# A feed-forward with a convolution: the taps of two of four chunks moved from TensorE to ScalarE and VectorE

## The chip, the core and the metric

One core of one Trainium2 chip runs the whole program in one launch. The metric is the device time of one execution in microseconds; a profiled execution also has a span, which is what the trace covers.

## The reference, cut to what matters

Two transformer layers follow each other on x of shape (8, 256, 128): cross-attention and a feed-forward, then cross-attention with a mask and a mixture of experts. The change is in the first feed-forward:

```python
h = bit_linear(x, w1)                  # quantised x @ w1.T, 128 -> 512
h = depthwise_conv1d(h.transpose(0, 2, 1), conv_w, conv_b)   # 3 taps along the 256 tokens, zero padding
h = jax.nn.silu(h.transpose(0, 2, 1))
return bit_linear(h, w2)               # quantise each row of h, @ w2.T, 512 -> 128
```

The convolution is per hidden unit: y[t] = w[0] h[t-1] + w[1] h[t] + w[2] h[t+1] + b. Since the hidden units lie on partitions here, the three weights are one scalar per partition each.

## The kernel before, in words

The program is written by hand, engine by engine, and ordered by semaphores only; each engine runs its list in order. The 512 hidden units are four chunks of 128 (FC = 4), the eight batches of 256 tokens go through a pipeline of steps.

Before the feed-forward, GpSimd multiplies the ternary first weight by each of the three taps (L849 to L852, `w1_taps`, 12 products of 128x128), TensorE transposes them (`ffn_weight_transposes`, L1657) and ScalarE copies them into `w1T[tap, chunk]` (`ffn_weight_copies`, L945). `ffn_hidden` (L1643) then makes the convolution a part of the product: for each chunk three matmuls into one PSUM tile, the middle tap over all 256 tokens (L1651), the left tap from tokens 0..254 into 1..255 (L1652), the right tap from 1..255 into 0..254 (L1653). An fp32 matmul shows as two records. A batch's four chunks take two PSUM banks (`hidden_ps`, L398); two batches alternate (r = 0, 1). A batch has two halves, chunks 0 and 1 and chunks 2 and 3, and `h_ps` counts halves.

The rest of one batch: ScalarE applies silu with the convolution's bias (`ffn_silu`, L891, into the single buffer `f_act`); TensorE transposes the four chunks into rows (`act_transposes`, L1935, banks 4 and 5); VectorE takes each row's absolute maximum and the factors (`quant_scale`, L1451, L1455 to L1465); ScalarE scales and rounds (`rounding`, L1114, L1118); VectorE clips (`quant_clip`, L1467, L1471 and L1475); TensorE transposes back (`int_transposes`, L1943, L1951); ScalarE copies (`int_copy`, L1121, L1125); TensorE multiplies by the second weight (`output`, L1954, L1960); VectorE adds to the residual and takes the layer norm's statistics (`residual`, L1477, L1481); GpSimd finishes the norm and adds the next layer's output bias (`ln_power` and `ln_apply`, L436 to L452, the last being L451); TensorE and ScalarE bring the normed tokens back to columns (`tokens`, L1964; `xT_copy`, L1128, L1130).

In one step b, TensorE does int_transposes(b-1), ffn_hidden(b+2), output(b-1), tokens(b-2), act_transposes(b+1). ScalarE does ffn_silu(b+1), int_copy(b-1), rounding(b), xT_copy(b-2). VectorE does keep_factors(b-1) (L1449), quant_scale(b), quant_clip(b), residual(b-1). Steps 0 to 4 come from `ffn_steps` (L390); the last three are written out with the start of the second layer's attention among them. After step 5 VectorE makes `low_parts(1, 0)` (L1273, L1278), the last piece that the next attention's first operands need before SyncE sends them through DRAM and back (`parts_store`, `stack_loads`); its first `scores` (L1639) follow, then transposes of the experts' weights (L1589) and `masked_max` on VectorE (L1268).

The stage begins inside the end of the first attention: the products of batch 0 (L1745), the transposes of attention's last output (L1842, L1850), half the products of batch 1, the projection (L1857), and on VectorE the last residual, layer norm and its factors (`residual_stats`, `ln_apply`, `quant_factors`) before the first quant_scale.

Of the kernel before, what the change touches and what calls it, by code (L numbers as in the profile page):

```python
# [74 lines left out]
def build(nc, inp, out):  # L75
# [9 lines left out]
    EC = EH // P  # L85
    GT = 4
# [15 lines left out]
    with ExitStack() as ctx:  # L102
# [143 lines left out]
        f_round = probs[:, 1, 0:2, :, :].rearrange("p j k q -> p (j k q)").rearrange("p (i h) -> p i h", i=NT)  # L246
        f_int = sb("f_int", [P, NT, FF], BF16)
# [29 lines left out]
        bias_ready, bo_ps, bo_new = sem("bias_ready"), sem("bo_ps"), sem("bo_new")  # L277
        x_biased = sem("x_biased")
        wT_ps, wT_sb = sem("wT_ps"), sem("wT_sb")
        f_stat, f_mean, f_tern = sem("f_stat"), sem("f_mean"), sem("f_tern")  # L280
# [51 lines left out]
        h_ps, h_act = sem("h_ps"), sem("h_act")  # L332
        g_ps, g_stat, g_round, g_int = sem("g_ps"), sem("g_stat"), sem("g_round"), sem("g_int")
# [469 lines left out]
        def _(eng):  # L803
# [44 lines left out]
            eng.wait_ge(f_tern, 8)  # L848
            for k in range(3):  # L849
                for c in range(FC):  # L850
                    last = eng.tensor_scalar(w1_taps[:, k, c, :], ffn_raw[:, 0, c, :], conv_w[:, c, k:k + 1], None, ALU.mult)
            last.then_inc(f_tern, 1)  # L852

            def add_output_bias():

                eng.wait_ge(ln_pre.xn, 3)
                eng.wait_ge(bo_new, 2)
# [87 lines left out]
        def ffn_weight_copies(eng, k):  # L945
            eng.wait_ge(wT_ps, k + 2)
            bank = (BANK_X + BANK_O)[k]
            if k < 3:
                dst = w1T[:, k, :, :].rearrange("p c h -> p (c h)")
# [35 lines left out]
        def attention_scalar(eng, l, part, between={}):  # L985
# [3 lines left out]
            def body(b, r):  # L989
                for n in range(H):  # L990
# [122 lines left out]
        def ffn_scalar(eng):  # L1113
# [31 lines left out]
            ffn_silu(eng, NB - 2, 0)  # L1145
            int_copy(NB - 4)
            context_copy(eng, a, 0, BANKS_HEAD[0])
            rounding(NB - 3)
            eng.wait_ge(a.qk_ps, 1)
# [3 lines left out]
            ffn_silu(eng, NB - 1, 1)  # L1153
            int_copy(NB - 3)
            rounding(NB - 2)
            xT_copy(NB - 4)
# [126 lines left out]
        def attention_vector(eng, l, part, between={}):  # L1283
# [3 lines left out]
            def body(b, r):  # L1287
                for n in range(H):
# [154 lines left out]
        def ffn_vector(eng):  # L1443
# [42 lines left out]
            def step(b, r):  # L1486
                if exists(b - 1):
                    keep_factors(b - 1)
                if exists(b):
                    quant_scale(b)  # L1490
                if exists(b):
                    quant_clip(b)
# [25 lines left out]
        def _(eng):  # L1518
# [36 lines left out]
            eng.wait_ge(f_mean, 1)  # L1555
# [12 lines left out]
            eng.wait_ge(bo_ps, 2)  # L1568
# [563 lines left out]
```

## Time and profile before

| | us |
|---|---|
| median of 3 runs | 563.39 (557.45 to 567.11) |
| the profiled execution's own time | 562.17 |
| its span | 560.4 |
| busy in it: TensorE | 476.8 (85%) |
| VectorE | 338.8 (60%) |
| ScalarE | 310.4 (55%) |
| GpSimd | 222.9 (40%) |
| L1651 to L1653, each 64 pairs of records | from 183.8 to 238.3 of the span |

Busy time of TensorE is that of its matmuls, whose ends are modelled; several records that overlap are merged in a timeline, so that a row "x2" gives the start of the first and the time to the end of the second. The feed-forward stage is about 184 to 262 of the span; the last part of it is shared with the second attention's start.

### The profile page before, as it was taken

The numbers are of one execution on the slowest core, as the hardware profiler recorded it, in microseconds if no ns is written. First come the engines' busy times: TensorE is split into PE (matmuls) and PEld (weight loads), VectorE is DVE, ScalarE is ACT, GpSimd is POOL, SyncE is SP. The second block draws the span as 40 slices with busy tenths as digits, with TensorE's granted clock in tenths as the row PEclk, the third lists the DMA queues.
The fourth block names the chain that finished last, engine by engine and source line by source line (L and its number), as shares of the span: only waits on it lengthen the run. The fifth ranks groups of instructions, "written<-read, shape, count | busy, mean of one in ns | idle before, by whom it ended". The sixth has DMA issues, their size and how long they took to land.

```text
span 560.4 us, 12414 instructions
## 1 busy us (share of the span) xinstructions
PE 476.8 (85%) x3906; PEld 394.6 (70%) x3906; DVE 338.8 (60%) x1238; ACT 310.4 (55%) x676; POOL 222.9 (40%) x456
## 2 busy tenths in 40 slices
PE   3389898999998899958899999998999897499970
PEld 1277666776765788947877777776777597489970
DVE  6777677877782157677677787786868243022203
ACT  3137666777766445655866755665556563155540
POOL 7963322122313124445000125345254467745550
PEclk9989999999999999977999999999999998699995
DMA  6613333333407970034533333332210201322107
GB/s 177 191 43 110 90 115 105 111 92 95 125 3 303 424 235 2 10 119 136 172 120 97 92 106 118 103 111 83 92 55 8 74 20 34 91 66 70 49 15 225
DMA packets 52266, 60.05 MB, mean 107 GB/s; under 512 B 7633, under 2 KB 43354, under 8 KB 50928
## 3 DMA queue, kind: packets, MB, share of 16 engines
q1 hardware_dynamic: 46672, 52.73, 30.1%
q0 software_dynamic: 2272, 4.24, 2.3%
q10 hardware_dynamic: 3264, 2.36, 1.4%
q8 instruction: 30, 0.49, 0.4%
q14 instruction: 28, 0.23, 0.1%
HBM read 30.01 MB, written 29.23 MB: 106 GB/s over the span
## 4 chain that ended last, share of the span: by engine, by line
PE 51%; DVE 5%; DMA 4%; issue 3%; another core or an unknown queue 3%; ACT 2%; POOL 1%; DVEq 0%; SPq 0%; POOLq 0%
PE ps L1690 6%; PE ps L1639 6%; PE ps L1730 6%; PE ps L1733 5%; PE ps L1879 5%; PE ps L1889 5%; PE ps L1651 3%; PE ps L1653 2%; PE ps L1652 2%; ACT probs L996 1%; PE ps L1624 1%; DMA k_blocks<-y_dram 1%; PE ps L1940 1%; PE ps L1857 1%
## 5 line engine op out<-in xcount | busy, mean ns | idle before, releaser
L996 ACT ACTIVATE probs<-ps 128x512 f32<-128x512 f32 x256 | 147.4, 597 | 79.4 <-PE ps L1733 73.7
L1639 PE MATMUL ps<-k_blocks,q_stacks 128*128 128x256 f32 x512 | 118.5, 315 | 12.5 <-DMA k_blocks<-k_dram 6.6
L1268 DVE CUSTOM_DVE_ANT_0 ps<-ps,mask_q 128x256 f32<-128x256 f32 x256 | 102.5, 452 | 36.4 <-PE ps L1639 35.4
L1733 PE MATMUL ps<-q_stacks,k_blocks 128*128 128x256 f32 x512 | 105.3, 289 | 0.9 <-DMA q_stacks<-maxT 0.8
L1733 PEld LDWEIGHTS ps<-q_stacks,k_blocks 128*128 128x128 f32 x512 | 86.8, 189 | 20.8 <-issue 10.8
L1292 DVE TENSOR_REDUCE row_max<-ps 128x2 f32<-128x512 f32 x128 | 84.3, 687 | 27.5 <-PE ps L1639 26.2
L1639 PEld LDWEIGHTS ps<-k_blocks,q_stacks 128*128 128x128 f32 x512 | 80.2, 195 | 18.6 <-DMA k_blocks<-k_dram 5.3
L1690 PE MATMUL ps<-probs,v_aug 128*32 128x256 f32 x1024 | 68.5, 385 | 5.5 <-ACT probs L996 3.7
L796 POOL TENSOR_SCALAR max_split<-row_max 128x16 fp32r<-128x16 f32 x32 | 6.5, 204 | 156.7 <-issue 66.7
L1730 PE MATMUL ps<-mask_k,neg_mask_eye 128*128 128x512 f32 x128 | 54.5, 426 | 0.6 <-ACT experts L902 0.5
L741 POOL DMA_INDIRECT y_dram<-x_ring x39 | 40.8, 1046 | 28.4 <-ACT x_ring L1078 20.3
L1879 PE MATMUL ps<-m_xT,m_w 128*128 128x128 f32 x312 | 43.7, 285 | 5.6 <-ACT m_xT L1065 3.3
L1414 DVE COPY m_w<-experts 128x512 f32 x39 | 16.4, 436 | 52.9 <-PE ps L1879 34.8
L1690 PEld LDWEIGHTS ps<-probs,v_aug 128*32 128x32 f32 x1024 | 27.5, 109 | 25.3 <-ACT probs L996 6.2
L1879 PEld LDWEIGHTS ps<-m_xT,m_w 128*128 128x128 f32 x312 | 39.6, 199 | 6.8 <-issue 5.2
L1889 PE MATMUL ps<-experts,m_h 128*128 x312 | 43.6, 286 | 0.7 <-issue 0.7
L1889 PEld LDWEIGHTS ps<-experts,m_h 128*128 128x128 f32 x312 | 40.2, 201 | 1.0 <-issue 0.9
L732 POOL DMA_INDIRECT slots_dram<-rows,r_slot x32 | 32.5, 1016 | 15.2 <-issue 8.6
L438 POOL TENSOR_SCALAR ln_ve<-ln_mv 128x2 f32<-128x2 f32 x24 | 5.8, 240 | 81.5 <-DVE ln_mv L433 81.5
L1268 DVE DVE_READ_ACCUMULATOR2_ANT row_max<- 128x1 f32 x256 | 36.1, 141 | 0.0
L1730 PEld LDWEIGHTS ps<-mask_k,neg_mask_eye 128*128 128x128 f32 x128 | 24.0, 188 | 13.8 <-issue 12.5
L1065 ACT ACTIVATE m_xT<-ps 128x128 f32<-128x128 f32 x39 | 10.8, 277 | 36.8 <-PE ps L1870 26.2
(221 smaller groups left out, 828.3 us busy)
## 6 DMA issues: line engine op xcount, KB each, us to landing
slots_dram<-x_ring SPq DMA_DIRECT2D x1, 10400.0 KB, 28.8
q_stacks<-q_dram SPq DMA_DIRECT2D x32, 256.0 KB
q_dram<-qk_parts SPq DMA_DIRECT2D x16, 384.0 KB, 3.7
k_dram<-qk_parts SPq DMA_DIRECT2D x16, 384.0 KB, 4.0
k_blocks<-k_dram SPq DMA_DIRECT2D x128, 48.0 KB
x_ring<-slots_dram SPq DMA_DIRECT2D x39, 65.0 KB
ctx_in<-ctx SPq DMA_DIRECT2D x16, 128.0 KB, 2.2
mask_in<-mask_Bx1xSxS_ik SPq DMA_DIRECT2D x8, 256.0 KB, 2.8
```

What stands on the lines that cost most here:

```text
L732: eng.indirect_dma_start(out=slots_dram[:, :], out_offset=bass.IndirectOffsetOnAxis(ap=r_slot[:, k, i:i + 1], axis=0), in_=rows[:, r, k, i ...
L741: eng.indirect_dma_start(out=y_dram[:, :], out_offset=bass.IndirectOffsetOnAxis(ap=x_ring[:, slot, D:D + 1].bitcast(U32), axis=0), in_=x_r ...
L996: eng.activation(probs[:, n // HPS % 2, n % HPS, :, :].rearrange("p k q -> p (k q)"), ps[:, head_bank(BANKS_T, n)[0], :], ACT.Exp).then_in ...
L1268: last = eng.tensor_tensor_reduce(out=scored, in0=scored, in1=mask_q[t % 2][:, i, :], scale=1.0, scalar=-3.0e38, op0=ALU.add, op1=ALU.max, ...
L1292: eng.tensor_reduce(row_max[:, :, n], ps[:, head_bank(BANKS_S, n)[0], :].rearrange("p (i k) -> p i k", i=NT), AX.X, ALU.max).then_inc(a.s_ ...
L1639: mm = eng.matmul(ps[:, bank, i * S:(i + 1) * S], q_stack[r][:, st, i * P:(i + 1) * P], k_blocks[r][:, st, j, :], start=True, stop=True)
L1651: eng.matmul(h[:, :], w1T[:, 1, c, :], x, start=True, stop=False)
L1690: mm = eng.matmul(ps[j * HR:(j + 1) * HR, bank, 0:S], v_aug[r][:, k, first:first + HR], probs[:, st % 2, j, k, :], start=(odd == 0 and k = ...
L1730: eng.matmul(ps[:, bank, :], neg_mask_eye[:, :], mask_k[r][:, :, :].rearrange("p i k -> p (i k)"), start=True, stop=False)
L1733: mm = eng.matmul(ps[:, bank, k * S:(k + 1) * S], k_blocks[r][:, st, j, k * P:(k + 1) * P], q_stack[r][:, st, :], start=(l == 0), stop=(l ...
L1879: mm = eng.matmul(ps[:, BANK_W[j % 2], c * P:(c + 1) * P], m_w[:, j % WR, c * P:(c + 1) * P], m_xT[:, j % 2, :], start=True, stop=True)
L1889: mm = eng.matmul(ps[:, BANK_Y[j % 2], 0:D], m_h[:, j % 2, c, :], experts[:, bass.ds(weight_at[j] + (EC + c) * P, D)], start=(c == 0), sto ...
```

## The change

With TAPPED = 2, chunks 0 and 1 stay as they are. For chunks 2 and 3 GpSimd copies the weight untouched, TensorE makes the middle product alone (with plain weights), ScalarE writes the product times the middle tap into `conv_out` (`conv_middle`), and VectorE adds the left and the right neighbour times their taps in place (`conv_sides`: two instructions, a wait for both, two more). `ffn_silu` is split: half 0 reads PSUM as before, half 1 reads `conv_out` after `conv_sides`. In ScalarE's step the order is now conv_middle(b+1), silu half 0 of b+1, int_copy(b-1), rounding(b), silu half 1 of b+1, xT_copy(b-2). In VectorE's step conv_sides(b+1) stands between quant_scale(b) and quant_clip(b). `h_act` now counts two per batch. `conv_out` lies in the end of the experts' buffer, unused until later. A few pairs of semaphores are merged (bo_ps and bo_new, f_mean and f_stat), with the same waits.

```diff
@@ GpSimd, weights
+            eng.tensor_copy(w1_taps[:, 1, TAPPED:FC, :], ffn_raw[:, 0, TAPPED:FC, :])
             for k in range(3):
-                for c in range(FC):
+                for c in range(TAPPED):
@@ ScalarE and VectorE
+        def conv_middle(eng, b, r):
+            eng.wait_ge(h_ps, b * 2 + 2)
+            if after(b, 1):
+                eng.wait_ge(h_act, 2 * (b - 1))
+            eng.activation(conv_out[:, r, 0, :], hidden_ps(r, 2), ACT.Copy, scale=conv_w[:, 2, 1:2])
+            eng.activation(conv_out[:, r, 1, :], hidden_ps(r, 3), ACT.Copy, scale=conv_w[:, 3, 1:2]).then_inc(h_mid, 1)
+        def conv_sides(eng, b, r):
+            eng.wait_ge(h_mid, b + 1)
+            chunks = (2, 3)
+            for c in chunks:
+                out, h = conv_out[:, r, c - 2, :], hidden_ps(r, c)
+                last = eng.scalar_tensor_tensor(out=out[:, 1:S], in0=h[:, 0:S - 1], scalar=conv_w[:, c, 0:1], in1=out[:, 1:S],
+                                                op0=ALU.mult, op1=ALU.add)
+            last.then_inc(h_conv, 1)
+            eng.wait_ge(h_conv, b * 2 + 1)
...
+            last.then_inc(h_conv, 1)
-        def ffn_silu(eng, b, r):
+        def ffn_silu(eng, b, r, half):
             if after(b, 0):
                 eng.wait_ge(g_ps, b * NT)
-            for c in range(FC):
-                eng.wait_ge(h_ps, b * 2 + c // 2 + 1)
-                last = eng.activation(f_act[:, c, :], hidden_ps(r, c), ACT.Silu, bias=conv_b[:, c:c + 1])
+            if half == 0:
+                eng.wait_ge(h_ps, b * 2 + 1)
+                for c in range(TAPPED):
+                    last = eng.activation(f_act[:, c, :], hidden_ps(r, c), ACT.Silu, bias=conv_b[:, c:c + 1])
+            else:
+                eng.wait_ge(h_conv, b * 2 + 2)
+                for c in range(TAPPED, FC):
+                    last = eng.activation(f_act[:, c, :], conv_out[:, r, c - TAPPED, :], ACT.Silu, bias=conv_b[:, c:c + 1])
             last.then_inc(h_act, 1)
@@ ScalarE, in the end of the first attention
                     if l == 0 and isinstance(b, int) and b == NB and n == 5:
                         eng.wait_ge(a.pv, NB * 4 - 1)
-                        ffn_silu(eng, 0, 0)
+                        conv_middle(eng, 0, 0)
+                        ffn_silu(eng, 0, 0, 0)
+                    if l == 0 and isinstance(b, int) and b == NB and n == 10:
+                        ffn_silu(eng, 0, 0, 1)
@@ ScalarE, one step
                 if exists(b + 1):
-                    ffn_silu(eng, b + 1, 1 - r)
+                    conv_middle(eng, b + 1, 1 - r)
+                    ffn_silu(eng, b + 1, 1 - r, 0)
                 if exists(b - 1):
                     int_copy(b - 1)
                 if exists(b):
                     rounding(b)
+                if exists(b + 1):
+                    ffn_silu(eng, b + 1, 1 - r, 1)
@@ VectorE, in the end of the first attention, and one step
+                    if l == 0 and isinstance(b, int) and b == NB and n == 6:
+                        conv_sides(eng, 0, 0)
...
+                quant_scale(b)
+                if exists(b + 1):
+                    conv_sides(eng, b + 1, 1 - r)
+                quant_clip(b)
@@ TensorE, ffn_hidden
-                eng.matmul(h[:, :], w1T[:, 1, c, :], x, start=True, stop=False)
...
+                if c >= TAPPED:
+                    mm = eng.matmul(h[:, :], w1T[:, 1, c, :], x, start=True, stop=True)
+                else:
...
@@ TensorE, ffn_weight_transposes
-                for c in range(FC):
+                for c in range(TAPPED if k in (0, 2) else FC):
```

## Rows read from the trace of the kernel before

**Rows 1.** Busy time in windows: us, then PE, PEld, DVE, ACT, POOL, clock, DMA.

```profile
40.00:60.00 20.00, 17.09 (x149) 13.45 (x147) 13.86 (x22) 13.46 (x28) 7.01 (x8) 1.00 0.35 108
...
218.48:225.69 7.21, 7.21 (x53) 6.50 (x51) 5.18 (x16) 4.08 (x10) 3.30 (x5) 1.00 0.01 2
...
241.00:251.00 10.00, 4.28 (x35) 3.43 (x36) 7.92 (x28) 6.24 (x13) 5.81 (x9) 0.75 0.45 139
```

**Rows 2.** Chain that ended last, 150 to 300: start, us, what.

```profile
241.78 0.48 DVE qk_parts L1278
...
250.81 0.79 PE ps L1639 x2
```

**Rows 3.** Timeline of TensorE: start, us, line, shapes, how many.

```profile
219.39 0.59 PE L1653 MATMUL ps<-xnT_all,w1T 128*128 128x255 f32 x2
219.82 0.59 PE L1651 MATMUL ps<-xnT_all,w1T 128*128 128x256 f32 x2
...
224.37 1.04 PE L1940 MATMUL ps<-ident,probs 128*128 128x128 f32 x8
```

**Rows 4.** Timeline of VectorE over one step; brackets hold idle time and releaser.

```profile
218.69 0.14 DVE L1449 COPY fa_last<-fa 128x2 f32<-128x2 f32 x1
...
220.34 0.23 DVE L1465 TENSOR_SCALAR fa<-fa,wq_stat 128x2 f32<-128x2 f32 x1
221.38 1.44 DVE L1471 TENSOR_SCALAR probs<-probs 128x512 f32<-128x512 f32 x2 [0.81 <-ACT probs L1118]
...
224.35 0.61 DVE L1481 SCALAR_TENSOR_TENSOR x_res<-ps,fa_last,x_res 128x128 f32<-128x128 f32 x2 [0.85 <-PE ps L1960]
...
225.90 0.14 DVE L1449 COPY fa_last<-fa 128x2 f32<-128x2 f32 x1
```

**Rows 5.** Timeline of VectorE from low_parts to the clip of batch 6.

```profile
241.41 0.45 DVE L1278 SCALAR_TENSOR_TENSOR qk_parts<-ps,bq,qk_parts 128x256 fp32r<-128x256 f32 x1
241.78 0.47 DVE L1278 SCALAR_TENSOR_TENSOR qk_parts<-ps,bk,qk_parts 128x256 fp32r<-128x256 f32 x1
242.17 0.16 DVE L1449 COPY fa_last<-fa 128x2 f32<-128x2 f32 x1
242.24 1.28 DVE L1455 TENSOR_REDUCE fa<-ps 128x1 f32<-128x512 f32 x2
...
244.83 1.01 DVE L1471 TENSOR_SCALAR probs<-probs 128x512 f32<-128x512 f32 x2 [0.75 <-ACT probs L1118]
...
246.42 0.60 DVE L1481 SCALAR_TENSOR_TENSOR x_res<-ps,fa_last,x_res 128x128 f32<-128x128 f32 x2
```

**Rows 6.** Timeline of TensorE, VectorE and ScalarE at the stage's start.

```profile
189.12 0.60 PE L1842 MATMUL ps<-ident,o_raw 128*128 128x128 f32 x4
...
193.44 0.61 PE L1857 MATMUL ps<-wo,o_normT 128*128 128x128 f32 x4
...
198.18 1.27 DVE L1455 TENSOR_REDUCE fa<-ps 128x1 f32<-128x512 f32 x2
...
186.78 1.28 ACT L896 ACT_TABLE_LOAD   x1 [2.41 <-PE ps L1653]
```

**Rows 7.** Timeline of ScalarE, one step.

```profile
224.57 0.38 ACT L1130 ACTIVATE xnT_all<-ps 128x256 f32<-128x256 f32 x1 [2.65 <-PE ps L479]
225.44 1.57 ACT L896 ACTIVATE probs<-ps,conv_b 128x256 f32<-128x256 f32 x4 [0.49 <-PE ps L1940]
```

**Rows 8.** Timeline of GpSimd, and of TensorE at the program's start.

```profile
221.76 0.77 POOL L451 TENSOR_TENSOR x_res<-x_res,bo 128x256 f32<-128x256 f32 x1
...
30.51 6.98 POOL L851 TENSOR_SCALAR probs<-raw,conv_w 128x128 f32<-128x128 f32 x12
...
38.05 0.60 PE L1667 MATMUL ps<-ident,probs 128*128 128x128 f32 x4
```

**Rows 9.** Timeline of VectorE and TensorE at the next attention's first maximum.

```profile
253.45 0.14 DVE L1268 DVE_READ_ACCUMULATOR2_ANT row_max<- 128x1 f32 x1
...
254.26 0.78 PE L1639 MATMUL ps<-k_blocks,q_stacks 128*128 128x256 f32 x2
```

More of the change, by code:

```diff
@@ L85, in build @@
     EC = EH // P
+    TAPPED = 2
     GT = 4
@@ L246, in build @@
         f_round = probs[:, 1, 0:2, :, :].rearrange("p j k q -> p (j k q)").rearrange("p (i h) -> p i h", i=NT)
+        conv_out = experts[:, E * EW - 4 * S:].rearrange("p (r c t) -> p r c t", r=2, c=2)
+        conv_in = experts[:, E * EW - 6 * S:E * EW - 4 * S].rearrange("p (r t) -> p r t", r=2)
         f_int = sb("f_int", [P, NT, FF], BF16)
@@ L332, in build @@
         h_ps, h_act = sem("h_ps"), sem("h_act")
+        h_mid, h_conv = sem("h_mid"), sem("h_conv")
         g_ps, g_stat, g_round, g_int = sem("g_ps"), sem("g_stat"), sem("g_round"), sem("g_int")
@@ L889, in _ @@
             moe_gpsimd(eng)
-        def ffn_silu(eng, b, r):
+        def conv_middle(eng, b, r):
[13 more added lines that the diff above has]
+            eng.wait_ge(h_conv, b * 2 + 1)
+            for c in chunks:
+                out, h = conv_out[:, r, c - 2, :], hidden_ps(r, c)
+                last = eng.scalar_tensor_tensor(out=out[:, 0:S - 1], in0=h[:, 1:S], scalar=conv_w[:, c, 2:3], in1=out[:, 0:S - 1],
+                                                op0=ALU.mult, op1=ALU.add)
+            last.then_inc(h_conv, 1)
+        def ffn_silu(eng, b, r, half):
             if after(b, 0):
                 eng.wait_ge(g_ps, b * NT)
-            for c in range(FC):
-                eng.wait_ge(h_ps, b * 2 + c // 2 + 1)
-                last = eng.activation(f_act[:, c, :], hidden_ps(r, c), ACT.Silu, bias=conv_b[:, c:c + 1])
+            if half == 0:
[6 more added lines that the diff above has]
+                    last = eng.activation(f_act[:, c, :], conv_out[:, r, c - TAPPED, :], ACT.Silu, bias=conv_b[:, c:c + 1])
             last.then_inc(h_act, 1)
@@ L1143, in ffn_scalar @@
             ffn_steps(eng, step, {1: lambda: attention_scalar(eng, 0, "tail")})
-            ffn_silu(eng, NB - 2, 0)
+            conv_middle(eng, NB - 2, 0)
+            ffn_silu(eng, NB - 2, 0, 0)
             int_copy(NB - 4)
@@ L1148, in ffn_scalar @@
             rounding(NB - 3)
+            ffn_silu(eng, NB - 2, 0, 1)
             eng.wait_ge(a.qk_ps, 1)
@@ L1151, in ffn_scalar @@
             xT_copy(NB - 5)
-            ffn_silu(eng, NB - 1, 1)
+            conv_middle(eng, NB - 1, 1)
+            ffn_silu(eng, NB - 1, 1, 0)
             int_copy(NB - 3)
             rounding(NB - 2)
+            ffn_silu(eng, NB - 1, 1, 1)
             xT_copy(NB - 4)
@@ L1488, in step @@
                     keep_factors(b - 1)
[L1489 to L1492, printed above, removed]
+                quant_scale(b)
+                if exists(b + 1):
+                    conv_sides(eng, b + 1, 1 - r)
+                quant_clip(b)
                 if exists(b - 1):
@@ L1582, in expert_transposes @@
             if u == 0:
-                eng.wait_ge(h_act, NB)
+                eng.wait_ge(h_act, 2 * NB)
             elif u < 3:
@@ L1646, in ffn_hidden @@
             if after(b, 1):
-                eng.wait_ge(h_act, b - 1)
+                eng.wait_ge(h_act, 2 * (b - 1))
             x = one(xnT_all, b)
@@ L1650, in ffn_hidden @@
                 h = hidden_ps(r, c)
-                eng.matmul(h[:, :], w1T[:, 1, c, :], x, start=True, stop=False)
-                eng.matmul(h[:, 1:S], w1T[:, 0, c, :], x[:, 0:S - 1], start=False, stop=False)
-                mm = eng.matmul(h[:, 0:S - 1], w1T[:, 2, c, :], x[:, 1:S], start=False, stop=True)
+                if c >= TAPPED:
+                    mm = eng.matmul(h[:, :], w1T[:, 1, c, :], x, start=True, stop=True)
+                else:
+                    eng.matmul(h[:, :], w1T[:, 1, c, :], x, start=True, stop=False)
+                    eng.matmul(h[:, 1:S], w1T[:, 0, c, :], x[:, 0:S - 1], start=False, stop=False)
+                    mm = eng.matmul(h[:, 0:S - 1], w1T[:, 2, c, :], x[:, 1:S], start=False, stop=True)
                 if c % 2 == 1:
@@ L1661, in ffn_weight_transposes @@
                 eng.wait_ge(ffn_loaded, 5 * DMA)
-                eng.wait_ge(bo_new, 2)
+                eng.wait_ge(bo_sum, 4)
             bank = (BANK_X + BANK_O)[k]
@@ L1935, in act_transposes @@
             def act_transposes(b):
-                eng.wait_ge(h_act, b + 1)
+                eng.wait_ge(h_act, 2 * (b + 1))
                 for i in range(NT):
@@ L1991, in ffn_tensor @@
             eng.wait_ge(a.ctx_in, DMA)
-            eng.wait_ge(h_act, NB - 1)
+            eng.wait_ge(h_act, 2 * (NB - 2) + 1)
             context_transposes(eng, a, BANKS_HEAD[0])
@@ L2012, in ffn_tensor @@
             eng.wait_ge(a.ctx_in, 2 * DMA)
-            eng.wait_ge(h_act, NB)
+            eng.wait_ge(h_act, 2 * (NB - 1) + 1)
             context_transposes(eng, a, BANKS_HEAD[1])
@@ L2084, in _ @@
             eng.wait_ge(f_stat, 2)
-            eng.matmul(ps[:, BANKS_PRE["mean"], 0:2], mean_ones[:, :], wq_stat[:, 0:2], start=True, stop=True).then_inc(f_mean, 1)
+            eng.matmul(ps[:, BANKS_PRE["mean"], 0:2], mean_ones[:, :], wq_stat[:, 0:2], start=True, stop=True).then_inc(f_stat, 1)
             eng.wait_ge(ln_pre.xn, 2)
@@ L2099, in _ @@
                 eng.matmul(ps[:, BANKS_PRE["bo"], l * D:(l + 1) * D], bv_wide[:, l, :], wo[l][:, :],
-                           start=True, stop=True).then_inc(bo_ps, 1)
+                           start=True, stop=True).then_inc(bo_sum, 1)
             eng.wait_ge(ln_pre.xs, 5)
```

14 lines of the change are left out of this document (7 added, 7 removed).

## The prediction

> **What bounds the kernel now.** I read the page first, then the busy time in windows over the feed-forward stage, then the chain of waits through it, and last the timelines of single engines for one step. In the windows the reader is to see that TensorE is the only full engine of the stage: in a step from 218.48 to 225.69 it is busy 7.21 of 7.21 us, VectorE 5.18, ScalarE 4.08, at a granted clock of 1.00, the level of 2.4 GHz [rows 1]. The chain of waits says the same: it lies on TensorE's lines 1651 to 1653, 1940, 1951 and 1960 without a break, leaves TensorE only at VectorE's `low_parts` of the next attention (241.78), goes through DRAM and comes back with the first scores at 250.81 [rows 2]. So what the stage is worth is read from when that `low_parts` and the batch-6 scale behind it run (242.24 [rows 5]).
>
> **TensorE: what goes.** One tap of one chunk is a pair of records, and the next pair starts 0.43 us later (219.39 to 219.82 [rows 3]). Two taps of two chunks go: 4 x 0.43 = 1.72 us a batch, 13.8 us over eight. The step of 7.21 us (218.69 to 225.90, from one keeping of the factors to the next [rows 4]) would be 5.49 us if TensorE stayed the bound. It does not, by the next paragraph.
>
> **VectorE: what comes.** Its step before is 7.21 us with two idle stretches, 0.81 (for the rounding) and 0.85 (for the output product) [rows 4]. Its pieces: factors kept and `quant_scale` 218.69 to 220.57, less 0.08 by which a following instruction starts ahead of an end, 1.80; `quant_clip` 1.59 where nothing stretches it (244.83, where two of L1471 take 1.01, to the residual's start at 246.42 [rows 5]); `residual` 1.55 (224.35 to 225.90 [rows 4]). New are four scalar_tensor_tensor of 128x255, PSUM and SBUF in, SBUF out. The nearest row is L1278 of `low_parts`, the same instruction with 128x256: 0.45 us, the next one 0.37 later, the one behind the pair 0.39 after the second's start [rows 5]. Two pairs with a full wait between them: 0.37 + 0.47 + 0.03 + 0.37 + 0.39 = 1.63. Sum: 1.80 + 1.63 + 1.59 + 1.55 = 6.57 us with no idle time at all. So VectorE, not TensorE, is the next bound, and the step falls from 7.21 to 6.57 and not to 5.49.
>
> One thing can lengthen it. Where GpSimd's last instruction of the layer norm (L451, 221.76) ran together with the clip, two L1471 took 1.44 [rows 4, 8] against 1.01 [rows 5], 0.43 more. In the new order the clip starts 1.80 + 1.63 = 3.4 us behind the step's start, and L451 starts 3.1 us behind it (218.69 to 221.76 [rows 4, 8]): it may hit or miss. So the step is 6.57 to 7.00; I take the middle, 6.79, since both rows are as near. The Trainium skill, page "SBUF — State Buffer", section "Who interferes with whom", says that VectorE and GpSimd share one pair of ports as an exclusive lock, that tensor_scalar in a two-port mode wants it and an instruction with at most one SBUF input does not; by it the clip may be stretched and the new instructions may not be, which is the 6.57 to 7.00; on the clip the trace agrees, 1.44 against 1.01, and on the new ones no row of before can show it. Were the new ones stretched as well, two of them by 0.43 each, the step would be 7.86.
>
> Bounds for the four together: below, two L1481 of half the width take 0.61 (224.35 [rows 4]), so 1.2; above, each at its full 0.47 and two stretched by 0.43, 2.74. I take 1.63, the same instruction at the same width.
>
> **ScalarE and the new waits.** Two copies of 128x256 out of PSUM come in ahead of the silu; L1130 is such a copy, 0.38 us [rows 7], the pair 0.66. ScalarE idles 2.65 + 0.49 us a step [rows 7], so they are hidden; without that cover they would cost 0.66 a step. The second silu pair now stands behind the rounding; its wait for `conv_sides` has the xnT copy and the next step's copies queued behind it; TensorE's act_transposes wait for that silu, and VectorE's next scale for those. That ring, from rows: half of the transposes 0.52 (224.37 [rows 3]), scale 1.80, the four 1.71 to their end, a silu pair 0.85 (half of four in 1.57 [rows 7], and an end), hand-overs 0.1, 4.98 us, shorter than 6.57: it leaves TensorE idle ahead of act_transposes, 6.79 - 5.49 = 1.3 us a step, and costs VectorE nothing. VectorE's own new wait, for the copies, has the clip queued behind it, but the copies run over 3 us ahead of it.
>
> **The start of the stage.** The products of batch 0 end 1.72 earlier, so the last transposes of attention (189.12 [rows 6]) and all that hangs on them, norm, projection, residual, layer norm and its factors, come 1.72 earlier, and VectorE reaches `quant_scale(0)` at 198.18 - 1.72 = 196.46. ScalarE's first silu of the stage now has the two copies and the wait for both halves ahead of its table load of 1.28 [rows 6]; what is queued behind is the copy that the projection wants, ready at 187.4 + 0.66 + 1.28 + 0.85 + 0.38 = 190.6, and the projection is not due before 193.44 - 1.72 = 191.7 [rows 6]. From 196.46 VectorE runs through: step 0 without residual 1.88 + 1.63 + 1.59 = 5.10 (its scale took 0.08 more at 198.18), then five steps of 6.79 and `low_parts` 0.76: 196.46 + 5.10 + 33.95 + 0.76 = 236.27 in place of 242.24 [rows 5]. Gain 5.97, at 6.57 a step 7.07, at 7.00 a step 4.92.
>
> **Behind it.** The way through DRAM takes its 8.5 us as before [rows 2], from an earlier start; it is under no load from this change. VectorE has one more `conv_sides` (batch 7) ahead of the first masked maximum, 1.63 less the 0.75 idle at 244.83 [rows 5]: 0.88 later against the scores. TensorE needs that maximum (ended 253.59) for the third scores, which it reaches 0.67 later (254.26 [rows 9]): 0.2 us lost. The rest, experts' transposes and loads, is triggered by these and moves along. At the program's start GpSimd makes 6 products and one copy in place of 12 products in 6.98 us [rows 8]; nobody waits for it before and nobody will; TensorE has four transposes fewer, four of which took 0.60 [rows 8], between maxima of VectorE: I take 0.2 gained, 0 to 0.4.
>
> **Sum.** 5.97 - 0.2 + 0.2 = 6.0 us. The profiled execution took 562.17 us (span 560.4 and 1.8 around it), 1.2 below the median of 563.39. From 562.17 it is 556.2; from the median 557.4, which is what I forecast.
>
> **Rivals.**
> TensorE stays the bound, VectorE's work fits in its gaps: 13.8 us less, 549.6. For it only that the chain before lies on TensorE; against it the sum of VectorE's own rows, 4.94 without any new work, which leaves 0.55 for four instructions of 0.37.
> No gain: the four instructions are dearer or stretched (2.3 us or more in place of 1.63), the step is 7.2, and only the start's 1.7 is left, 0 to 1.7 in all: 561.7 to 563.4. For it: the upper bound 2.74 holds it; and VectorE at 0.88 more ahead of the masked maximum can give back what is left. Against it: L1278.
> Slower: TensorE's clock falls, since the step now has 1.3 us of idle time in 6.79. Then 5.49 us of work becomes 10.98 at the level of 1.2 GHz, 3.77 more than before in each of five steps, less the start's 1.7: 17 us, 580. It decides from a granted mean of 0.73 down (5.49 / 0.73 = 7.5 = 7.21 + 1.7 / 5). For it: 0.75 from 241 to 251, where TensorE was busy 4.28 of 10 us. Against it: from 40 to 60 it was busy 17.09 of 20 us, with gaps, and had 1.00 [rows 1]; the new step, 5.49 of 6.79, looks more like that stretch. The Trainium skill, page "TensorE: Matmul & The Clock Gate", section "What's actually happening", calls the lower level the state that only activity lifts; by that rule a stage that loses work on TensorE is the one at risk, and the row from 40 to 60 speaks against it here.
>
> **How the numbers follow.** Chances: the forecast 0.70, no gain 0.19, TensorE stays the bound 0.06, slower by the clock 0.05. The forecast's own range is 556.3 (6.57 a step) to 558.5 (7.00). Single runs of the kernel before lie from 557.45 to 567.11, 4 to 6 us from their median, and a median of few runs may be 3 us off; with the case of no gain on the one side and part of the other on the other side that gives 552 to 564. The bound of 2%, about what a measurement of this kernel can tell from no change, is 552.1 and 574.7. Faster by more: the 0.06, and a little of the forecast by scatter, 0.08. Slower by more: 0.04, most of the clock's case. Within: 0.88.
>
> **What would show it.** VectorE has next to no idle time from its first scale of the stage to `low_parts`, its step is 6.6 to 7.0 us, and the new instructions take 0.37 to 0.47 each. TensorE waits about 1.3 us a step ahead of line 1940's transposes, for a silu, at a granted clock of 1.00. The batch-6 scale starts near 236. The clip shows 1.0 or 1.44 for two of L1471, which tells the two ends apart. The first scores of the next attention come 6 us earlier, and the end as well. I am wrong if VectorE still idles in the steps (TensorE or ScalarE sets them), if the clock is below 1.00 between 200 and 235, or if the gain at the first scores is not there at the end.

## The result, and the profile after

The changed kernel takes 559.10 us (median of 22 runs) against 562.04 us of the kernel before (22 runs). The ratio is 0.9953, with an interval of [0.9932, 0.9975]: 2.6 us less (1.4 to 3.8), below the 2% that count as a difference. The forecast was 6.0 us less. One of the 22 runs of the changed kernel took 617.34 us, at a granted clock of 0.748, and isn't in the ratio. The profiled execution took 560.85 us, span 559.1.

The windows of the changed kernel: three steps, the stage, and the stretch behind it (columns as in [rows 1]):

```profile
208.70:215.26 6.56, 5.50 (x43) 4.78 (x42) 6.17 (x22) 4.75 (x12) 3.26 (x5) 1.00 0.01 5
215.26:222.01 6.75, 5.91 (x45) 5.14 (x44) 6.27 (x23) 5.18 (x13) 3.25 (x5) 1.00 0.01 2
222.01:228.57 6.56, 5.52 (x43) 4.80 (x42) 6.17 (x23) 4.78 (x12) 3.25 (x5) 1.00 0.00 1
200.00:235.00 35.00, 30.88 (x227) 26.83 (x228) 31.99 (x100) 26.49 (x60) 13.75 (x21) 1.00 0.19 59
241.00:251.00 10.00, 6.90 (x41) 6.19 (x40) 6.84 (x26) 3.60 (x7) 3.29 (x5) 0.50 0.32 93
```

A step is 6.56 to 6.75 us in place of 7.21. TensorE, full before, is busy 5.5 of 6.56 at a granted clock of 1.00. VectorE's busy time is 6.17, and its timeline shows that the rest is no waiting: no row carries a bracket.

```profile
208.70 0.14 DVE L1495 COPY fa_last<-fa 128x2 f32<-128x2 f32 x1
208.75 1.28 DVE L1501 TENSOR_REDUCE fa<-ps 128x1 f32<-128x512 f32 x2
...
210.35 0.24 DVE L1511 TENSOR_SCALAR fa<-fa,wq_stat 128x2 f32<-128x2 f32 x1
210.50 0.86 DVE L910 SCALAR_TENSOR_TENSOR experts<-ps,conv_w,experts 128x255 f32<-128x255 f32 x2
211.39 0.87 DVE L916 SCALAR_TENSOR_TENSOR experts<-ps,conv_w,experts 128x255 f32<-128x255 f32 x2
212.18 0.95 DVE L1517 TENSOR_SCALAR probs<-probs 128x512 f32<-128x512 f32 x2
213.05 0.75 DVE L1521 TENSOR_SCALAR f_int<-probs 128x512 bf16<-128x512 f32 x2
213.72 0.60 DVE L1527 SCALAR_TENSOR_TENSOR x_res<-ps,fa_last,x_res 128x128 f32<-128x128 f32 x2
...
215.26 0.14 DVE L1495 COPY fa_last<-fa 128x2 f32<-128x2 f32 x1
```

Against [rows 4], the two idle stretches are gone and the four new instructions stand in their place, 1.68 us from the first one to the clip (210.50 to 212.18). TensorE now waits for the second silu, ahead of the transposes of each step; its timeline, one row a step:

```profile
213.32 1.09 PE L1989 MATMUL ps<-ident,probs 128*128 128x128 f32 x8 [1.06 <-ACT probs L930]
219.87 1.09 PE L1989 MATMUL ps<-ident,probs 128*128 128x128 f32 x8 [0.84 <-ACT probs L930]
226.62 1.09 PE L1989 MATMUL ps<-ident,probs 128*128 128x128 f32 x8 [1.04 <-ACT probs L930]
```

In these steps it went as forecast. The chain of waits behind the stage, from `low_parts` to the first scores (start, us, what), shows the first loss:

```profile
235.56 0.49 DVE qk_parts L1322
...
236.72 3.94 DMA k_dram<-qk_parts
...
242.47 3.96 DMA k_blocks<-k_dram
...
246.47 0.80 PE ps L1685 x2
```

`low_parts` is 6.2 us earlier than in [rows 2, 5] (235.56 against 241.78 for its second half), the scores only 4.3 (246.47 against 250.81). The way through DRAM, with the same DMAs, took 1.9 us longer. More goes in the last batch of attention 1, whose code wasn't touched. Timelines of GpSimd and ScalarE there, changed kernel:

```profile
425.00 1.10 POOL L736 DMA_INDIRECT slots_dram<-rows,r_slot  x1 [0.91 <-POOL r_slot L724]
426.41 0.97 POOL L736 DMA_INDIRECT slots_dram<-rows,r_slot  x1 [0.30 <-issue]
...
426.15 0.60 ACT L1030 ACTIVATE probs<-ps 128x512 f32<-128x512 f32 x1 [0.27 <-issue]
430.90 0.60 ACT L1030 ACTIVATE probs<-ps 128x512 f32<-128x512 f32 x1 [4.15 <-remote]
```

and in the kernel before:

```profile
431.82 1.11 POOL L732 DMA_INDIRECT slots_dram<-rows,r_slot  x1 [0.90 <-POOL r_slot L720]
433.23 0.97 POOL L732 DMA_INDIRECT slots_dram<-rows,r_slot  x1 [0.30 <-issue]
...
432.71 0.60 ACT L996 ACTIVATE probs<-ps 128x512 f32<-128x512 f32 x1 [0.27 <-PE ps L1733]
435.37 1.30 ACT L996 ACTIVATE probs<-ps 128x512 f32<-128x512 f32 x2 [2.06 <-PE ps L1733]
```

At the same exponential ScalarE stands still for 4.15 us, 2.1 more than before, and the profile names no releaser in the kernel ("remote").

### The profile page after: what moved, and what is told of

It reads as the page before. It is cut to its first block, busy times and chain, and to the rows that moved or that the text cites. A ratio compares the mean times of both kernels' runs of the same rounds, so it can differ in the third digit from the quotient of the medians.

```text
span 559.1 us, 12334 instructions
## 1 busy us (share of the span) xinstructions
PE 467.4 (84%) x3838; PEld 384.8 (69%) x3838; DVE 349.8 (63%) x1270; ACT 316.0 (57%) x692; POOL 219.1 (39%) x451
## 4 chain that ended last, share of the span: by engine, by line
PE 43%; DVE 9%; issue 6%; ACT 4%; DMA 4%; SPq 2%; POOL 2%; another core or an unknown queue 1%; POOLq 0%; DVEq 0%; ACTq 0%
PE ps L1739 6%; PE ps L1779 5%; PE ps L1928 5%; PE ps L1685 5%; PE ps L1938 5%; PE ps L1782 5%; ACT probs L1030 2%; PE ps L1670 1%; DMA k_blocks<-y_dram 1%; SPq L536 1%; DVE ps L1312 1%; PE ps L1906 1%; DVE qk_parts L1322 1%; DMA m_w<-L_ffn_fc_w 1%; PE ps L1822 1%
## 5 line engine op out<-in xcount | busy, mean ns | idle before, releaser
L1685 PE MATMUL ps<-k_blocks,q_stacks 128*128 128x256 f32 x512 | 119.8, 318 | 10.4 <-DMA k_blocks<-k_dram 4.3
L1685 PEld LDWEIGHTS ps<-k_blocks,q_stacks 128*128 128x128 f32 x512 | 81.4, 198 | 16.7 <-DVE row_max L1336 4.8
L1102 ACT ACTIVATE m_xT<-ps 128x128 f32<-128x128 f32 x39 | 10.8, 277 | 41.8 <-PE ps L1919 25.9
```

The costliest lines, as they stand in the source:

```text
L1685: mm = eng.matmul(ps[:, bank, i * S:(i + 1) * S], q_stack[r][:, st, i * P:(i + 1) * P], k_blocks[r][:, st, j, :], start=True, stop=True)
```

## The experiments

All profiles of this study go into one table first; each column is the distance between two starts in the timelines. A: attention 0, first to last of its scores. B: first product of the stage to first scale. C: first scale to batch-6 scale. D: batch-6 scale to first scores of attention 1. E: in attention 1, from the fifth rank sum (line 1825 before, 1874 after) to the sixth. F: fifth rank sum to GpSimd's first scatter behind it. G: ScalarE's idle time at the exponential shown above.

| profile | A | B | C | D | E | F | G |
|---|---|---|---|---|---|---|---|
| before | 136.26 | 14.33 | 44.06 | 8.57 | 17.95 | 5.01 | 2.06 |
| b_again | 136.44 | 14.32 | 44.07 | 8.56 | 18.48 | 5.00 | 2.10 |
| pad_before | 137.29 | 14.33 | 44.06 | 8.64 | 17.95 | 5.00 | 2.15 |
| clip1_before | 136.04 | 14.33 | 44.06 | 8.73 | 20.81 | 4.66 | 4.19 |
| after | 134.62 | 12.61 | 40.35 | 10.45 | 20.67 | 4.67 | 4.15 |
| a_again | 137.87 | 12.61 | 40.38 | 10.59 | 20.68 | 4.68 | 4.25 |
| pad_pe | 141.24 | 12.61 | 40.70 | 9.91 | 20.59 | 4.67 | 4.22 |
| pad_act | 134.76 | 12.61 | 41.02 | 8.54 | 19.29 | 4.68 | 4.15 |
| tapped3 | 135.74 | 13.47 | 39.51 | 9.18 | 19.39 | 4.66 | 4.25 |
| clip1_after | 136.49 | 12.61 | 39.09 | 8.58 | 20.78 | 4.68 | 4.27 |
| twice | 135.40 | 12.60 | 50.54 | 8.97 | 20.37 | 4.67 | 4.18 |
| late_scatter | 135.56 | 12.60 | 41.00 | 8.59 | 18.50 | 5.04 | 2.21 |
| clip1_late | 138.37 | 12.61 | 37.45 | 8.63 | 18.02 | 5.04 | 2.20 |
| clip1_late_2 | 138.70 | 12.60 | 37.47 | 10.42 | 20.04 | 5.04 | 2.22 |

**Both kernels once more (b_again, a_again), no edit.**

> The kernel before once more, unchanged, for the scatter of its profile. In its first profile the batch-6 scale started at 242.24, the low parts ended at 242.26 and the first scores came 8.55 us later (250.81), and the MoE layers' up products of the first late tiles started at 476.90, 487.57, 492.13, 494.10, 496.59. Theory chance (the way through DRAM and the MoE hand-over differ from one execution to the next): the 8.55 moves by 1 us or more, or the gaps between those up products (10.7, 4.6, 2.0, 2.5) move by 1 us or more. Theory change (both are set by the order of the program): all of these repeat within 0.4 us, relative to the scale.

> The changed kernel once more, unchanged. In its first profile the batch-6 scale started at 236.02, the low parts ended at 236.04 and the first scores came 10.43 us later (246.47); up products 472.68, 482.31, 489.40, 493.16, 495.41 (gaps 9.6, 7.1, 3.8, 2.3). Both theories: VectorE's step 6.5 to 6.8 us with no idle time, scale at 235.5 to 237. Theory chance: the 10.43 falls to 8.5 to 9.5, and the gaps change by 1 us or more, so the end's gain over the kernel before lies anywhere from 1 to 6 us in a single profile. Theory change: 10.0 to 10.8 and the same gaps again, the time 1 to 3 us below the kernel before in every round.

B and C repeat within 0.03 us in each kernel, D within 0.15, G within 0.1; so these differences are no scatter of a single execution, as far as two profiles of each can tell. A does scatter, 134.62 and 137.87 for the same code ahead of the change, and so does the MoE hand-over, the gaps between the experts' products (10.7 and 4.6 in the first profile of the kernel before, 14.4 and 3.8 in the second). The second profile of the changed kernel spans 563.4 us and the first one 559.1; 2.6 us of this are already there at the batch-6 scale (238.60 against 236.02), ahead of all that is compared here. Its ten runs give a ratio of 0.9955 [0.9924, 0.9986], the same gain again. By these two pairs the hand-over is chance, and the way through DRAM and the late batch belong to the change; for the way through DRAM the later runs take this back.

**One chunk instead of two (tapped3).**

```diff
-    TAPPED = 2
+    TAPPED = 3
-            chunks = (2, 3)
+            chunks = (3,)
```

> Three chunks keep their taps on TensorE, one is given to ScalarE and VectorE. Theory VectorE is the bound of the changed kernel: its step here is 1.80 + two instructions that wait for one another, 0.9, + 1.59 + 1.55 = 5.85 us, below TensorE's 7.21 - 0.86 = 6.35, so the bound goes back to TensorE: step 6.3 to 6.4, TensorE without idle time again, VectorE idle 0.5 a step, batch-6 scale at 235.5 to 237 (the start 0.86 later than in the changed kernel, five steps of 0.2 less), time 557 to 560 as the changed kernel's. Rival, the ring of silu, transposes and scale sets the changed kernel's step (a wait, not VectorE's work): the ring is only some 0.8 us shorter here and TensorE still idles before the transposes; step below 6.3 or, if the ring stays, 6.5 to 6.8.

```profile
215.10:221.40 6.30, 6.30 (x48) 5.69 (x47) 5.81 (x21) 4.53 (x11) 3.65 (x5) 1.00 0.01 3
221.40:227.66 6.26, 6.26 (x47) 5.67 (x46) 5.87 (x20) 4.49 (x11) 3.29 (x5) 1.00 0.00 1
```

These windows of two steps show TensorE full again, 6.30 of 6.30, at about the 6.35 that one chunk leaves it, and the time is the same as with two chunks: 0.9944 [0.9915, 0.9973]. The rival, by which TensorE still idles ahead of the transposes, falls. Of VectorE's expected 0.5 us idle time nothing is seen either: the second part of its clip took 1.29 us in the first of these steps instead of 0.75, and the first part 1.43 in the other. With both engines full, this run doesn't tell which of them sets the step.

**The clip in one instruction, in both kernels (clip1_after, clip1_before).**

```diff
-                    eng.tensor_scalar(f_round[:, i, :], f_round[:, i, :], ROUND, 127.0, ALU.subtract,
+                    eng.tensor_scalar(f_int[:, i, :], f_round[:, i, :], ROUND, 127.0, ALU.subtract,
                                       ALU.min).then_inc(g_int, 1)
-                for i in range(NT):
-                    eng.wait_ge(g_int, b * 2 * NT + i + 1)
-                    eng.tensor_scalar(f_int[:, i, :], f_round[:, i, :], -128.0, None, ALU.max).then_inc(g_int, 1)
```

> The changed kernel with the clip in one instruction for each half instead of two (subtract and min, written straight to the int tile; the lower bound of -128 is never reached, as the factors scale to 127). Theory VectorE is the bound: a pair of L1521, 0.75 with its waits, goes out of each step: 6.56 becomes 5.8, still VectorE without idle time (TensorE would do 5.49), batch-6 scale 6 x 0.75 = 4.5 us earlier, at 231.5. Rival, the ring or TensorE sets the step: 6.2 or more. For the end: if a gain in this stage reaches the end, 554 to 555.5 us against 559.1 of the changed kernel; if what comes later (the way through DRAM, the MoE hand-over) swallows it, 557.5 or more.

> The kernel before with the clip in one instruction for each half (as in the run of the changed kernel with one clip, where the step fell from 6.56 to 5.9). Theory TensorE is the bound of the kernel before: VectorE's 0.75 us less a step are idle time more, the step stays 7.2 (7.15 to 7.25), the batch-6 scale starts 44.06 behind the first one as in both profiles of before (within 0.8, since a clip that is done earlier can only bring the int transposes forward in the first and last step), time within 1 us of before. Rival (VectorE or the ring over it sets the step of before as well): step 6.5 to 6.9, time 2 to 4 us less.

One step in windows, first of the changed kernel with one clip:

```profile
216.39:222.28 5.89, 5.70 (x46) 4.96 (x44) 5.50 (x20) 5.00 (x12) 3.26 (x5) 1.00 0.00 0
```

then of the kernel before with one clip:

```profile
218.26:225.47 7.21, 7.21 (x51) 6.50 (x51) 4.51 (x16) 4.08 (x11) 3.30 (x5) 1.00 0.01 2
```

The same 0.67 us taken from VectorE shortens the step by 0.67 with the change and by nothing without it (7.21, VectorE busy 4.51 of it). This pair tells the bounds apart most plainly. Missed is the 4.5 us in all, and with it a time of 554 to 555.5: C fell by 1.3 only. Three steps took 5.9, but an early one 8.25 and the last one 7.67, in which ScalarE's rounding stands behind a copy that waits 1.49 us for attention's context transposes on TensorE. The times: 0.9898 [0.9844, 0.9952] with the change, 1.0039 [1.0003, 1.0075] without. The latter computes less and is a little slower, with the stall in G and 2.9 us more in E than before.

**The neighbours added twice (twice).**

```diff
-            for c in chunks:
-                out, h = conv_out[:, r, c - 2, :], hidden_ps(r, c)
...
+            for n in range(4):
+                for c in chunks:
+                    out, h = conv_out[:, r, c - 2, :], hidden_ps(r, c)
+                    o, i, k = ((1, 0, 0), (0, 1, 2))[n % 2]
...
```

> The changed kernel with each neighbour's product added twice: eight instructions of conv_sides a batch in place of four, with a wait between pairs as there (the result of the convolution is another one). Theory VectorE is the bound: each step 1.70 to 1.77 us longer (two pairs at 0.86 and 0.87), 8.25 to 8.5 without idle time of VectorE, first scale to batch-6 scale 40.35 + 6 x 1.73 = 50.7 against 44.06 in the kernel before, so the kernel is slower than before: 50.7 - 44.06 - 1.72 = 4.9 us more, 566 to 569. Rival (a ring of waits with slack on VectorE sets the step): below 7.5 a step, and no slower than before.

Steps of 8.18, 8.36 and 8.18 (8.25 to 8.5 expected), C 50.54 against 50.7, ratio 1.0138 [1.0084, 1.0192], that is 7.8 us more than before (4.9 expected, and the losses in E are in it). What is added to VectorE stands on the path: four more instructions cost 1.62 and 1.61 a step, as much as the first four were priced at.

**Where D comes from (pad_pe).**

```diff
+                for _ in range(10):
+                    eng.wait_ge(const_ready, 3)
                 eng.wait_ge(h_act, 2 * (b + 1))
```

(Two such waits share an instruction, hence five: the trace has 40 records more for the 80 waits.)

> The changed kernel with 40 more instructions in TensorE's order, five ahead of each batch's act_transposes: waits for a semaphore that has long been there, in the 1 us a step in which TensorE idles. In both profiles of the changed kernel the first scores come 10.45 and 10.59 us after the batch-6 scale's start, in both of the kernel before 8.57 and 8.56; one of SyncE's eight k_blocks issues (L494) takes 1.67 and 1.73 us there instead of 0.37, and a transfer of instructions (queue q8, as many transfers as TensorE's order needs) falls into just that stretch (242.4 and 245.2); in the kernel before it falls 4 us ahead of the scale (238.0). Theory instructions (the transfer of TensorE's instructions holds up SyncE's issue): with 35 instructions more by then, it falls earlier, no L494 takes over 0.6 us, and scale to scores is 8.5 to 8.8; time 1 to 2 us below the changed kernel's. Theory load (the new order of VectorE and ScalarE makes the way through DRAM longer): 10.4 to 10.6 as before, with the long L494 wherever the transfer falls.

The lever failed: the transfer came 5.7 us behind the scale instead of 6.5, still among SyncE's issues, one of which took 2.00, and D was 9.91 (ratio 0.9979 [0.9944, 1.0014]). What can be said comes from the profiles together. The transfers meant are those of queue q8, of 16 KB each. That they are TensorE's is inferred and not shown: there are 30 in the kernel before and with one chunk, whose orders of TensorE are longer, and 29 in all kernels with two chunks, though the 40 instructions of pad_pe left it at 29. In five profiles (after, a_again, pad_pe, tapped3, clip1_late_2) a transfer of TensorE's instructions falls among the four issues, one issue takes 1.24 to 2.00, and D is 9.18 to 10.59; in the other nine it falls elsewhere, none takes over 0.45, and D is 8.54 to 8.97. The cleanest pair is one kernel profiled twice. SyncE's timeline in clip1_late:

```profile
241.12 0.37 SPq L492 DMA_DIRECT2D q_stacks<-q_dram  x1
241.53 1.67 SPq L495 DMA_DIRECT2D k_blocks<-k_dram  x4
```

and in clip1_late_2, whose last of the four is shown below it:

```profile
241.75 0.37 SPq L492 DMA_DIRECT2D q_stacks<-q_dram  x1
242.16 2.88 SPq L495 DMA_DIRECT2D k_blocks<-k_dram  x4
...
243.46 1.58 SPq L495 DMA_DIRECT2D k_blocks<-k_dram  x1
```

with, in the DMA queues of its 243.4 to 243.6, the transfer of instructions (packets, MB, share):

```profile
q8 instruction: 1, 0.02, 35.3%
```

In clip1_late that transfer came at 247.16. So D's loss goes with the coincidence of the two, and the same kernel has it in one execution and not in the other. The coincidence alone isn't enough, though: in the changed kernel a q8 transfer began at 148.75 and took 1.29, and the k_blocks issues that fell on it, at 149.38 and 149.85, took 0.42 and 0.37. Nor is all of D in the issue, which is 1.30 us longer in the changed kernel where D is 1.9 longer. What moves the transfer by 4 us against the scale (6.5 behind it there, 10.8 in clip1_late) is open, and it wasn't tried to take it away altogether. The Trainium skill, page "Perfetto Trace Analysis", section "DMA Instruction — HWDGE (DVE, Sync)", says that a DMA issue's profiled time includes a wait for the lock on the descriptor generator; the long issue has room for such a wait, but no row here shows who held a lock.

**Where E comes from (pad_act, pad_before).** The same ten waits ahead of the xnT copy on ScalarE; eight, later six, in the kernel before.

> The changed kernel with 40 more instructions in ScalarE's order, five ahead of each batch's xnT copy, waits for a semaphore that has long been there, where ScalarE idles. In all four profiles with the change ScalarE stands still for 4.15 to 4.27 us at one exponential of the last batch of attention 1 (the second one of four behind the wait for a1_pv, L1030; the page calls its end remote), and that batch takes 20.67 and 20.68 us from one rank sum to the next against 17.95 and 18.48 in the kernel before. Theory position (it comes from where ScalarE stands in its instructions, 29 more than before by then): with 40 more it is at another place of the order or gone, and that batch takes 18 to 18.6; time 1.5 to 2.5 us less than the changed kernel's unless the new place is as bad. Theory moment (it comes from what GpSimd, SyncE or a DMA does at that time): it stays at the same exponential, 4.1 to 4.3.

> The kernel before with 29 more instructions in ScalarE's order (waits for a semaphore that has long been there, ahead of each batch's xnT copy), so that it has as many as the changed kernel; TensorE's and VectorE's orders stay as they are. Theory position: the stall of 4.2 us at that exponential of the last batch of attention 1 shows up here too, that batch takes 20.2 to 20.8 instead of 17.95 and 18.48, and the kernel is 2 to 2.5 us slower than before, though it computes the same in the same order. Theory moment: no stall, 17.9 to 18.6 and the time of the kernel before within 1 us.

Theory position falls twice. With 40 more instructions ScalarE stands still at the same exponential (4.15 us; ratio 0.9962 [0.9928, 0.9995]); the kernel before, with as many as the changed one, doesn't (E 17.95; 0.9986 [0.9950, 1.0021]). And clip1_before has the stall with ScalarE's order of the kernel before. What goes along with it in the table is F: where GpSimd's scatters start 4.66 to 4.68 us behind the rank sum ScalarE stalls, 8 of 8; where they start at 5.00 or later it doesn't. So the scatters were moved.

**Later scatters (late_scatter, and with one clip: clip1_late, clip1_late_2).**

```diff
+            for n in range(3):
+                eng.tensor_copy(delay[:, 3 * t + n, :, :], r_chosen[:, :, :, 0])
             eng.tensor_copy(r_slot[:, :, :], r_chosen[:, :, :, 0]).then_inc(a.slot, 1)
```

> The changed kernel with three small copies on GpSimd ahead of the routing scatters of each batch of attention 1, so that these start some 0.45 us later. In the seven profiles in which ScalarE stands still for 4.2 us at the exponential of the last batch of attention 1, GpSimd's first scatter of that stretch starts 4.66 to 4.68 us behind the rank sum ahead of it; in the three in which ScalarE doesn't, 5.00 to 5.01. ScalarE's order decides nothing, as 29 or 40 more instructions in it changed nothing. Theory coincidence (ScalarE stands still when the scatters start at that earlier moment against it): with the scatter at 5.05 to 5.2 the stall is gone, and that batch takes 17.9 to 18.6 us from one rank sum to the next instead of 20.7; time 2 to 2.5 us below the changed kernel's. Rival (the stall comes from something else that the 0.33 us go along with): the stall stays at 4.1 to 4.3.

> Both together: the changed kernel with the clip in one instruction and the scatters 0.45 us later. Theory VectorE bound and coincidence: first scale to batch-6 scale 39.1 as with one clip alone (44.06 before), way through DRAM 8.6 if the transfer of TensorE's instructions falls elsewhere than on SyncE's issues (10.4 if not), last batch of attention 1 18 to 18.6; 1.72 + 4.97 + 0 + 0 = 6.7 us less than before, so 555 to 557. If the stall stays: 2.2 less of that, 557.5 to 559.

> The kernel with one clip and the later scatters once more, unchanged, since its six times lay from 549.37 to 559.26. Theory coincidence: no stall of ScalarE in the last batch of attention 1 again (17.9 to 18.6 us) with the first scatter 5.0 to 5.1 behind the rank sum; first scale to batch-6 scale 37.4 to 39.1; way through DRAM 8.6, or 10 to 10.6 if the transfer of TensorE's instructions falls into SyncE's issues this time. Time: 1.72 + 5 to 6.6 less than the kernel before, 554.5 to 557 in the median. If attention 0's own length (134.6 to 141.2 us in twelve profiles, with the same order) made the two fastest, they don't come again in most runs and the median stays at 557.

GpSimd and ScalarE in late_scatter, to be set beside the changed kernel's above:

```profile
424.60 1.11 POOL L739 DMA_INDIRECT slots_dram<-rows,r_slot  x1 [0.90 <-POOL r_slot L727]
426.01 0.97 POOL L739 DMA_INDIRECT slots_dram<-rows,r_slot  x1 [0.30 <-issue]
...
425.37 0.60 ACT L1033 ACTIVATE probs<-ps 128x512 f32<-128x512 f32 x1 [0.27 <-PE ps L1785]
428.18 1.30 ACT L1033 ACTIVATE probs<-ps 128x512 f32<-128x512 f32 x2 [2.21 <-issue]
```

With 0.37 us of delay the stall is gone, in all three profiles (2.20 to 2.22). But E is 18.50, 18.02 and 20.04, and the stall isn't all of it. Windows from the fifth rank sum to the sixth (columns as in [rows 1]), of the changed kernel, pad_act, late_scatter and clip1_late_2:

```profile
420.33:441.01 20.68, 16.86 (x137) 11.69 (x135) 8.52 (x49) 10.14 (x25) 9.08 (x27) 0.92 0.21 54
418.29:437.58 19.29, 15.48 (x137) 11.11 (x135) 8.51 (x49) 10.14 (x25) 9.37 (x27) 1.00 0.21 54
419.56:438.06 18.50, 15.46 (x136) 11.09 (x135) 8.60 (x49) 10.34 (x25) 9.74 (x30) 1.00 0.19 46
419.85:439.89 20.04, 16.97 (x137) 11.79 (x135) 8.60 (x49) 10.32 (x25) 9.49 (x30) 0.91 0.21 54
```

The first two rows have the stall and the last two don't; the first and the last have a fall of TensorE's clock (to a mean of 0.72 from 431 to 437 in both) and the middle two don't. It is so over all 14 profiles: with the stall E is 20.37 to 20.81 where the mean clock is 0.92 (six profiles) and 19.29 and 19.39 at 1.00; without it 20.04 at 0.91 (one) and 17.95 to 18.50 at 1.00 (five). By the means the stall is worth 1.2 us at a clock of 1.00 and 0.6 at the lower one, the clock 1.3 us with the stall and 1.9 without it. The clock's part was not tested. In the 6 us ahead of its fall TensorE was busy 3.58 us in the changed kernel (426.33 to 432.33), and as much in the same stretch of pad_act (424.29 to 430.29), whose clock stayed up.

The time doesn't confirm a gain by the later scatters alone: 0.9978 [0.9941, 1.0015] for late_scatter, where the first rank interval of attention 1 was 24.35 us against 22.24. That delaying the scatters takes the stall away is shown; why, and why the change moves them by 0.33 us, is not.

The version with one clip and later scatters gave 0.9824 [0.9759, 0.9889], from six times that spread from 549.37 to 559.26, and, run again, 0.9881 [0.9825, 0.9937] (555.35 us median against 562.07). It beats the kernel before in both, and is below the changed kernel's 0.9953 as well; clip1_after alone gave 0.9898 [0.9844, 0.9952], so what the later scatters add to the clip isn't shown. C is 37.46 there and not 39.09, by the early step, 6.65 instead of 8.25; that step lies between 6.65 and 8.32 in the changed kernels (8.87 in twice), and its cause wasn't followed up.

## Why the prediction was right to the stage's end, and too large for the whole

**The bound moves to VectorE: right.** The same 0.67 us off VectorE is worth 0.67 a step after the change and nothing before it; twice the new work costs 1.6 a step more. With half of it TensorE is full again, VectorE too.

**The step: right in four of five, at its lower end.** 6.56 in two steps and 6.75 in the one between them, against 6.57 to 7.00, and in the last 7.40 with the 0.76 of `low_parts` in it; the first of the five, 7.68, lies outside. The four instructions took 1.68 for 1.63. The clip wasn't stretched in these steps (0.95). The page "SBUF — State Buffer" of the Trainium skill, section "Who interferes with whom", agrees on the new instructions, 0.86 and 0.87 a pair in each step; its lock isn't seen on the clip at 212.18, which ran beside GpSimd's L455 (211.79, 0.72 long) at 0.95 a pair; here the measurement decides.

**The stage's start: right.** B fell from 14.33 to 12.61, the 1.72 forecast. **The sum over the six steps: 0.5 short.** 39.81 from first scale to batch-6 scale was forecast, 40.35 and 40.38 came: the first step took 5.40 for 5.10, and the next one 7.68 (0.65 idle for the rounding, 0.41 more in a clip). VectorE in that step:

```profile
205.15 0.43 DVE L1517 TENSOR_SCALAR probs<-probs 128x512 f32<-128x512 f32 x1 [0.50 <-ACT probs L1155]
205.72 0.43 DVE L1517 TENSOR_SCALAR probs<-probs 128x512 f32<-128x512 f32 x1 [0.15 <-ACT probs L1155]
206.07 1.17 DVE L1521 TENSOR_SCALAR f_int<-probs 128x512 bf16<-128x512 f32 x2
```

The prediction gave VectorE next to no idle time from its first scale on; in this step it has some. The absolute 236.02 against 236.27 looks better than it is, and that is luck: the stage's first product came 0.8 us earlier in this profile than before (183.06 against 183.85), as attention 0 was 1.6 us shorter (A) behind a start 0.9 later. One reading of the prediction is off without weight: the chain of the kernel before leaves TensorE at the residual (239.86) and not first at `low_parts`.

**"The way through DRAM takes its 8.5 us as before": failed**, 10.45 and 10.59 in both profiles of the changed kernel. The DMAs are the same, but a transfer of TensorE's instructions fell among their issues. As clip1_late shows, it needn't. **"The rest moves along": failed** in one batch: E is 20.7 in place of 17.95 and 18.48, 0.6 to 1.2 us of it by a stall that depends on a third of a microsecond and the rest by TensorE's clock, 0.92 in place of 1.00 there.

**The two small terms.** Of 0.2 gained at the program's start nothing is seen: attention 0's first scores come at 30.94 and 30.23, before at 30.08 and 30.22. Of 0.2 lost at the first masked maximum nothing either: from the first scores to the third ones it is 3.46 us, before 3.45.

**The sum by these profiles:** 1.72 + 3.70 - 1.95 (D, 8.57 to 10.52 in the mean) - 2.46 (E, 18.22 to 20.68) = 1.0 us, against 2.6 (1.4 to 3.8) by the runs. The two terms that failed, both put at nothing in the prediction, come to 4.4 us, and 3.4 of the forecast 6.0 are missing. That they are all of it isn't shown: other parts scatter by more (A by 6.6 us over all profiles), and two kernels whose profiles have D at 8.54 and 8.59, pad_act and late_scatter, were no faster as a whole (0.9962 and 0.9978). The median is nearer to the forecast time, 559.10 against 557.4, than the gain is to the forecast gain; that is luck in part, as the kernel before came out at 562.04 in 22 runs and the forecast started from 563.39. By the prediction's own last sign it is wrong here: of 4.3 us at the first scores 2.6 are there at the end.

**The rivals.** TensorE stays the bound: no, it idles 0.84 to 1.06 a step (1.3 forecast). No gain from dearer instructions: no. Slower by the clock: 1.00 from 200 to 235, with TensorE busy 30.88 of 35 us. Behind the stage it fell in both kernels, to 0.50 from 237.90 to 251.50 here and from 245.95 to 256.15 before, each time behind 4 us in which TensorE was busy only 1.85 and 1.43 us; so the 0.50 from 241 to 251 against the 0.75 of [rows 1] shows a longer fall and another part of it, not a deeper one. The rule of the page "TensorE: Matmul & The Clock Gate" of the Trainium skill, section "What's actually happening", that only activity lifts the clock, goes with this later stretch; in the stage, with 1.06 us idle a step, the clock stayed up.

## What to carry to other kernels

Once the bound leaves an engine, price the next one by the sum of its own rows, and confirm it by taking the same work from it in both kernels: what gains in one and not in the other names the bound. A gain in a stage isn't a gain at the end: it shifts all that follows against transfers and other engines, and untouched code can lose microseconds by that. Compare intervals between fixed points over several profiles, not absolute times of one, and look at the granted clock of an interval before a wait in it is named as the cause.

## What the runs showed of the hardware

One of four SyncE DMA issues of 0.37 us took 1.24 to 2.00 where a 16 KB transfer of instructions (queue q8) fell among them (5 of 5 profiles, and 0 of 9 without); elsewhere such a transfer left issues at 0.42 and 0.37. The last batch of attention 1 is 1.3 to 1.9 us longer where its mean granted clock is 0.91 or 0.92 in place of 1.00. ScalarE stands still for 4.15 to 4.27 us at one exponential when GpSimd's scatters start 0.33 us earlier against it (8 of 8, and 0 of 6); what holds it stays open. A ScalarE copy of 128x256 out of PSUM takes 0.47 us with a scale for each partition, against 0.38 of [rows 7].
